# A scatter that waits for its second predecessor when the one before it has the same expert

## The chip, the cores and the metric

One core of one Trainium2 chip runs the whole program. The metric is the device time of one execution in microseconds, as the median of the runs shown. A core has five engines that run beside each other and meet at semaphores: TensorE (PE, matmuls), VectorE (DVE), ScalarE (ACT), GpSimd (POOL) and SyncE (SP, which here only issues DMAs). An indirect DMA is issued by POOL, which makes its descriptors from a list of row numbers; the data then moves on the DMA engines, and a semaphore rises by 16 when all of it has landed.

## The reference, cut to what matters

The layer is a gated attention block followed by a mixture of experts. The attention part makes `x` (1024 tokens of 256 numbers). The second part is what the change touches:

```python
h = _layernorm(x)                                   # 1024 x 256
logits = h @ router_w                               # 8 experts
top_logits, top_indices = jax.lax.top_k(logits, 2)  # 2 experts for each token
scores = softmax(top_logits)
out[token] = sum over its 2 experts e of score * (silu(g) * u) @ w2[e],  g, u = split(h[token] @ w1[e])
shared = silu(h @ w_gate) * (h @ w_up) @ w_down
x = x + tanh(g_ffn) * (out + shared)
```

So each token's row of the result gets three contributions: one from the shared expert, and one from each of its two routed experts. The two experts of a token are always different ones.

With the reference's own inputs the router gives the eight experts 273, 247, 243, 252, 258, 238, 250 and 287 of the 2048 picks (worked out with the reference's formulas on its inputs). In blocks of 128 that is 3, 2, 2, 2, 3, 2, 2 and 3 blocks, 19 in all.

## The kernel before, in words

The program first does the attention part and the shared expert, which it writes to the output in DRAM as plain rows. Beside it, it sorts the 2048 picks by expert into NB = 23 blocks of 128 slots, the most that eight experts can need. Each expert starts a new block, so an expert's last block can hold empty slots, and blocks beyond the last expert's (19 to 22 with these inputs) hold nothing but empty slots. They are computed all the same, with the last expert's weights. An empty slot's row number points at 128 spare rows behind the output, one for each partition.

Then comes the block loop, b = 0 to 22, on all engines at once:

- POOL gathers block b+4's token rows from DRAM (`gather`, L341). It can do so once PE has transposed block b+1, since there are three buffers.
- PE transposes block b+1's tokens (L1072) and block b-1's activations (L1163), runs the up and gate matmuls of block b (L1151) and the down matmuls of block b-1 (L1173, L1176), in this order in a row.
- ACT and DVE evict each step: silu (L923), the product (L738), the halves of the activations (L927, L746), and the block's result: ACT's `y_high` (L932), then DVE's `y_sum` (L752), which ends the result of a block in one of three buffers `ysb` and raises `y_ready`. While the loop runs up to block 14 or so, ACT and DVE also prepare the weights of the last experts (L795, L418, L423).
- POOL adds block b's 128 result rows to the output rows in DRAM with an indirect DMA that accumulates (L360). Below this DMA is called the scatter of block b.

Every scatter waits for the landing of the one before it (L359, semaphore `y_added`), because two accumulating DMAs on the same row would lose one of the additions. DVE's `y_sum` of block b waits for the landing of scatter b-3, whose buffer it overwrites (L751). SP waits for all scatters at the end (L313). POOL's instructions stand in the order gather(b+4), scatter(b), gather(b+5), and so on; the order on each engine is the order in which the code is written.

The block's expert number is worked out on DVE in `block_experts` (L659 to L666), long before the loop; PE, ACT and DVE read it into a register with `value_load` for each block (L1181, L919, L733).

Of the kernel before, what the change touches and what calls it, by code (L numbers as in the profile page):

```python
# [5 lines left out]
def gated_attention_moe(nc, x, xT, ctx_w, bk, small, w1, w2, wg, wu, wd, out):  # L6
    f32 = mybir.dt.float32
    i32 = mybir.dt.int32
# [3 lines left out]
    ALU = mybir.AluOpType  # L12
# [3 lines left out]
    P = 128  # L16
# [32 lines left out]
    with ctx:  # L49
# [3 lines left out]
        def sem(name):  # L53
# [109 lines left out]
        rows = sb("rows", [P, NB], i32)  # L163
        bexp = sb("bexp", [P, NB])
        bexpi = sb("bexpi", [P, NB], i32)

        sumsq_s = sb("sumsq_s", [P, 2])
        nexp_s = sb("nexp_s", [P, 2], i32)
# [52 lines left out]
        xg_in = [sem(f"xg_in{i}") for i in range(3)]  # L221
        xT_done, xh_ready, xl_ready, gate_done, up_done, silu_ready, act_ready = (
            sem(n) for n in ("xgT_done", "xh_ready", "xl_ready", "gate_done", "up_done", "silu_ready", "act_ready"))
        aT_done, ah_ready, al_ready, y_done, yhi_ready, y_ready, y_added = (
            sem(n) for n in ("aT_done", "ah_ready", "al_ready", "y_done", "yhi_ready", "y_ready", "y_added"))

        SIM_BANK = (0, 1, 3, 6)
        G_BANK, U_BANK, Y_BANK = (0, 1, 3), (2, 7, 4), (7, 4, 3)
# [31 lines left out]

        EARLY = E // 2
        NORM_SLOTS = (6, 10, 16, 21)

        def norm_bank(e):
            return bank[6 if e < EARLY else 1][:, 3 * e:3 * e + 3]
# [8 lines left out]
        @block.sync  # L274
        def _(sp):
            def raw1(e):
                if e >= 2:
                    sp.wait_ge(low1_ready, KC * (e - 1))
                sp.dma_start(stage[:, e % 2, 0:N1], w1[e]).then_inc(raw1_in[e % 2], 16)

            def raw2(e):
                sp.dma_start(stage[:, e % 2, N1:], w2[e]).then_inc(raw2_in[e % 2], 16)

            sp.dma_start(ctx_wk[0:C, :], ctx_w).then_inc(ctx_in, 16)
            for hf in range(2):
                sp.dma_start(xT_sb[:, :, hf * 512:(hf + 1) * 512], xT[hf]).then_inc(xT_in[hf], 16)
                sp.dma_start(x_sb[:, hf * HT:(hf + 1) * HT, :], x[:, hf * HT:(hf + 1) * HT, :]).then_inc(x_in[hf], 16)
            sp.dma_start(raws[:, 0:NS].rearrange("p (k f) -> p k f", k=KC), wg).then_inc(wg_in, 16)
            sp.dma_start(raws[:, NS:].rearrange("p (k f) -> p k f", k=KC), wu).then_inc(wu_in, 16)
            raw1(0)  # L290
            raw2(0)
            raw1(1)
            raw2(1)
            sp.dma_start(wd_sb[:, :, :], wd).then_inc(down_in, 16)

            sp.wait_ge(warm_ready, 1)
            sp.dma_start(h_dram[T:T + P, :], zeros).then_inc(h_out, 16)
            sp.dma_start(out[T:T + P, :], zeros).then_inc(sum_out, 16)
            for hf in range(2):
                sp.wait_ge(h_ready, HT * (hf + 1))  # L300
                sp.dma_start(h_t[:, hf * HT:(hf + 1) * HT, :], h_sb[:, hf * HT:(hf + 1) * HT, :]).then_inc(h_out, 16)
            for e in range(2, E):
                raw1(e)
                sp.wait_ge(low2_ready, e - 1)
                raw2(e)
                if e in (2, 4):
                    hf = e // 2 - 1
                    sp.wait_ge(sum_ready, HT * (hf + 1))
                    sp.dma_start(out_t[:, hf * HT:(hf + 1) * HT, :], x_sb[:, hf * HT:(hf + 1) * HT, :]).then_inc(sum_out, 16)

            sp.wait_ge(h_out, 48)
            sp.wait_ge(sum_out, 48)
            sp.wait_ge(y_added, 16 * NB)  # L313

        @block.gpsimd
        def _(pool):
# [36 lines left out]
            for b in range(NB):  # L353
                if b + 4 < NB:
                    pool.wait_ge(xT_done, b + 2)
                    gather(b + 4)
                pool.wait_ge(y_ready, b + 1)
                if b:
                    pool.wait_ge(y_added, 16 * b)  # L359
                pool.indirect_dma_start(out=out, out_offset=bass.IndirectOffsetOnAxis(ap=rows[:, b:b + 1], axis=0),  # L360
                                        in_=ysb[b % 3], in_offset=None, compute_op=ALU.add).then_inc(y_added, 16)

        @block.vector
        def _(dve):
# [294 lines left out]
            def block_experts():  # L659
                link(dve.tensor_tensor(bge[:, :, :], iota_b[:, :].unsqueeze(2).to_broadcast([P, NB, E]),  # L660
                                       bend[:, :].unsqueeze(1).to_broadcast([P, NB, E]), ALU.is_ge))
                link(dve.tensor_reduce(bexp[:, :], bge[:, :, :], AX.X, ALU.add))
                link(dve.tensor_scalar(bexp[:, :], bexp[:, :], float(E - 1), None, ALU.min))
                link(dve.tensor_copy(bexpi[:, :], bexp[:, :]))
                link(dve.tensor_tensor(bge[:, :, :], iota_e[:, :].unsqueeze(1).to_broadcast([P, NB, E]),
                                       bexp[:, :].unsqueeze(2).to_broadcast([P, NB, E]), ALU.is_equal))  # L666
# [81 lines left out]
            def y_sum(i):  # L748
                dve.wait_ge(yhi_ready, i + 1)
                if i >= 3:  # L750
                    dve.wait_ge(y_added, 16 * (i - 2))  # L751
                dve.scalar_tensor_tensor(ysb[i % 3], bank[Y_BANK[i % 3]][:, D:2 * D], y_f[:, i, 1:2], yhi[i % 3],  # L752
                                         ALU.mult, ALU.add).then_inc(y_ready, 1)

# [491 lines left out]
```

## Time and profile before

| what | value |
|---|---|
| time, median of 3 runs | 247.73 us (246.23 to 250.28) |
| the profiled execution's own time | 248.39 us |
| its span, first to last instruction | 246.7 us |
| PE busy | 217.2 us (88%) |
| DVE busy | 164.0 us (66%) |
| ACT busy | 133.7 us (54%) |
| POOL busy | 69.5 us (28%) |
| the 23 scatters on POOL | 36.1 us, 1570 ns each |

The profiled execution took 1.7 us more than its span, which is what lies around the first and last instruction, and 0.66 us more than the median. POOL's busy time in a scatter is the making of the DMA's descriptors; the DMA lands later. A rise of the busy share says little by itself: what matters is which wait ends last at each step.

### The profile page before, as it was taken

The numbers are of one execution on the slowest core, as the hardware profiler recorded it, in microseconds if no ns is written. First come the engines' busy times: TensorE is split into PE (matmuls) and PEld (weight loads), VectorE is DVE, ScalarE is ACT, GpSimd is POOL, SyncE is SP. The second block draws the span as 40 slices with busy tenths as digits, with TensorE's granted clock in tenths as the row PEclk, the third lists the DMA queues.
The fourth block names the chain that finished last, engine by engine and source line by source line (L and its number), as shares of the span: only waits on it lengthen the run. The fifth ranks groups of instructions, "written<-read, shape, count | busy, mean of one in ns | idle before, by whom it ended". The sixth has DMA issues, their size and how long they took to land.

```text
span 246.7 us, 4099 instructions
## 1 busy us (share of the span) xinstructions
PE 217.2 (88%) x1202; PEld 133.2 (54%) x1202; DVE 164.0 (66%) x477; ACT 133.7 (54%) x236; POOL 69.5 (28%) x66
## 2 busy tenths in 40 slices
PE   7985999999999567989988999989989999999930
PEld 2652344647984223458845655556656676666620
DVE  1789899956667496784386677778787855555420
ACT  2348578266910952183556786868767444444320
POOL 5000000000000000051014464774646655653322
PEclk9999599999999977999999999999999999999996
DMA  6999120020016102418055337476232243242221
GB/s 162 417 420 429 69 85 0 1 88 0 1 23 242 78 0 89 166 53 282 9 225 154 49 64 254 90 215 146 46 66 44 45 69 60 47 70 39 28 36 21
DMA packets 9094, 27.02 MB, mean 110 GB/s; under 512 B 1234, under 2 KB 4434, under 8 KB 7666
## 3 DMA queue, kind: packets, MB, share of 16 engines
q1 hardware_dynamic: 4512, 20.47, 22.3%
q0 software_dynamic: 4416, 6.03, 14.5%
q10 hardware_dynamic: 146, 0.27, 0.5%
q8 instruction: 11, 0.18, 0.4%
q14 instruction: 9, 0.07, 0.1%
HBM read 21.39 MB, written 5.37 MB: 109 GB/s over the span
## 4 chain that ended last, share of the span: by engine, by line
PE 60%; DVE 20%; DMA 6%; ACT 6%; issue 5%; POOLq 1%; DVEq 0%; ACTq 0%
PE bank L1151 19%; PE bank L1118 11%; PE bank L1173 7%; DMA out_rows<-early,rows 6%; PE bank L1163 3%; PE bank L1176 3%; PE bank L1102 2%; PE bank L964 2%; PE bank L1103 2%; PE bank L1104 2%; DVE wsl L517 2%; DVE early L577 2%; PE bank L1033 1%; PE bank L1072 1%; DVE mid L474 1%
## 5 line engine op out<-in xcount | busy, mean ns | idle before, releaser
L341 POOL DMA_INDIRECT mid<-h_rows,rows x23 | 29.8, 1297 | 122.8 <-DVE rows L676 101.4
L1151 PE MATMUL bank<-w1h,mid 128*128 x184 | 58.5, 379 | 0.0
L360 POOL DMA_INDIRECT out_rows<-early,rows x23 | 36.1, 1570 | 49.2 <-DVE early L752 43.2
L1151 PE MATMUL bank<-w1l,mid 128*128 x92 | 34.9, 379 | 0.0
L795 ACT ACTIVATE w1h<-stage,wscale 128x1024 f16<-128x1024 f32 x16 | 18.0, 1139 | 22.8 <-DVE wscale L406 22.8
L1118 PE MATMUL bank<-wd_sb,early 128*128 128x256 f32 x128 | 29.1, 382 | 0.8 <-DVE early L577 0.8
L1102 PE MATMUL bank<-hTh,wsh 128*128 128x512 f16 x64 | 25.5, 399 | 4.1 <-DVE early L577 3.3
L1151 PEld LDWEIGHTS bank<-w1h,mid 128*128 128x128 f16 x184 | 18.1, 98 | 18.9
L932 ACT ACTIVATE early<-bank,y_f 128x256 f32<-128x256 f32 x23 | 10.9, 474 | 30.4 <-PE bank L1176 30.4
L1118 PEld LDWEIGHTS bank<-wd_sb,early 128*128 128x128 f32 x128 | 23.9, 190 | 4.4 <-DVE early L577 1.3
L1103 PE MATMUL bank<-hTl,wsh 128*128 128x512 f16 x64 | 25.4, 396 | 0.0
L1104 PE MATMUL bank<-hTh,wsl 128*128 128x512 f16 x64 | 25.1, 393 | 0.0
L738 DVE SCALAR_TENSOR_TENSOR xT_sb<-bank,act_e,sg 128x512 f32<-128x512 f32 x23 | 17.2, 747 | 10.1 <-PE bank L1151 10.0
L1173 PE MATMUL bank<-w2h,early 128*128 x92 | 21.7, 274 | 1.5 <-DVE early L746 1.5
L923 ACT ACTIVATE sg<-bank,silu_e 128x512 f32<-128x512 f32 x23 | 15.8, 688 | 12.6 <-PE bank L1151 12.6
L1173 PE MATMUL bank<-w2l,early 128*128 x92 | 21.7, 273 | 0.0
L418 DVE SCALAR_TENSOR_TENSOR w1l<-stage,wscale,w1h 128x1024 f16<-128x1024 f32 x16 | 20.3, 1276 | 0.0
L752 DVE SCALAR_TENSOR_TENSOR early<-bank,y_f,early 128x256 f32<-128x256 f32 x23 | 11.1, 483 | 13.4 <-ACT early L932 13.4
L680 DVE SCALAR_TENSOR_TENSOR mid<-bank,mid 128x256 f16<-128x256 f32 x23 | 9.7, 423 | 11.1 <-ACT mid L873 11.1
L746 DVE SCALAR_TENSOR_TENSOR early<-early,bank 128x512 f16<-128x512 f16 x23 | 15.7, 683 | 1.9 <-ACT early L927 1.1
L785 ACT ACTIVATE w1h<-stage 128x1024 f16<-128x1024 f32 x16 | 16.8, 1050 | 0.0
L964 PE MATMUL bank<-warm 128*128 128x512 bf16 x43 | 15.2, 526 | 1.3 <-DVE warm L438 1.3
(187 smaller groups left out, 351.1 us busy)
## 6 DMA issues: line engine op xcount, KB each, us to landing
stage<-in_w SPq DMA_DIRECT2D x8, 1024.0 KB, 4.8
stage<-in_w SPq DMA_DIRECT2D x8, 512.0 KB, 4.0
xT_sb<-in_xT SPq DMA_DIRECT2D x2, 512.0 KB, 6.4
x_sb<-in_x SPq DMA_DIRECT2D x2, 512.0 KB, 7.1
w1l<-in_wg SPq DMA_DIRECT2D x1, 1024.0 KB, 9.6
w1l<-in_wu SPq DMA_DIRECT2D x1, 1024.0 KB, 11.5
wd_sb<-in_wd SPq DMA_DIRECT2D x1, 1024.0 KB, 19.3
h_rows<-xT_sb SPq DMA_DIRECT2D x2, 512.0 KB, 2.6
```

Source lines behind the costliest of these rows:

```text
L341: pool.indirect_dma_start(out=xg[b % 3], out_offset=None, in_=h_dram, in_offset=bass.IndirectOffsetOnAxis(ap=rows[:, b:b + 1], axis=0)).th ...
L360: pool.indirect_dma_start(out=out, out_offset=bass.IndirectOffsetOnAxis(ap=rows[:, b:b + 1], axis=0), in_=ysb[b % 3], in_offset=None, comp ...
L418: dve.scalar_tensor_tensor(w1l[:, e, k, :], stage[:, e % 2, k * F2:(k + 1) * F2], wscale[:, e, 0:1], w1h[:, e, k, :], ALU.mult, ALU.subtra ...
L738: dve.scalar_tensor_tensor(act[:, :], bank[2][:, :], act_e[:, bass.ds(e, 1)], sg, ALU.mult, ALU.mult).then_inc(act_ready, 1)
L795: se.activation(w1h[:, e, k, :], stage[:, e % 2, k * F2:(k + 1) * F2], ACT.Copy, scale=wscale[:, e, 0:1]).then_inc(high1_ready, 1)
L964: pe.matmul(bank[b][:, :], warm[:, 0:P], warm[:, :], start=True, stop=True)
L1102: pe.matmul(b[:, :], wh_, hTh[:, k, cols], start=(k == 0), stop=False)
L1103: pe.matmul(b[:, :], wh_, hTl[:, k, cols], start=False, stop=False)
L1104: last = pe.matmul(b[:, :], wl_, hTh[:, k, cols], start=False, stop=(k == KC - 1))
L1118: last = pe.matmul(bank[Y_BANK[n_down % 3]][:, 0:D], saT[:, m, c * P:(c + 1) * P], wd_sb[:, m, :], start=(m == 0), stop=(m == SC - 1))
L1151: last = pe.matmul(bank[(0, 2)[side]][:, :], x_[s][:, k * P:(k + 1) * P], w_[:, bass.ds(e, 1), k, side * F:(side + 1) * F].rearrange("p a ...
L1173: pe.matmul(y[:, 0:D], aTh[:, c * P:(c + 1) * P], w_[:, bass.ds(e, 1), c, :].rearrange("p a d -> p (a d)"), start=(c == 0 and w_ is w2h), ...
```

## The change

`block_experts` gets three more DVE instructions. They make an integer for each block from 1 on: 16 if its expert differs from the block before it or if it is a padding block (expert number 8 before it is cut to 7), and 0 otherwise. The single semaphore `y_added` becomes two, one for even and one for odd blocks. From block 3 on POOL loads that integer into a register and waits for the preceding scatter's count less 16 plus the register: that is the preceding scatter's landing if the integer is 16, and nothing new if it is 0. Then it raises a semaphore that nobody waits for, waits for the second predecessor's landing, and issues the scatter as before. `y_sum` and SP wait for the same landings as before under the new names.

```diff
@@ SBUF and semaphores
+        apart = sb("apart", [P, NB])
+        aparti = sb("aparti", [P, NB], i32)
...
+        y_added = [sem(f"y_added{i}") for i in range(2)]
+        rows_free = sem("rows_free")
...
+        def landed(b):
+
+            return 16 * (b // 2 + 1)
@@ SP
-            sp.wait_ge(y_added, 16 * NB)
+            for b in (NB - 2, NB - 1):
+                sp.wait_ge(y_added[b % 2], landed(b))
@@ POOL
                 if b + 4 < NB:
                     pool.wait_ge(xT_done, b + 2)
                     gather(b + 4)
+                if b >= 3:
+                    other = pool.value_load(aparti[0:1, b:b + 1], min_val=0, max_val=16)
+                    pool.wait_ge(y_added[(b - 1) % 2], other + (landed(b - 1) - 16))
+                    pool.sem_inc(rows_free, 1)
+                elif b:
+                    pool.wait_ge(y_added[b - 1], 16)
+                if b >= 2:
+                    pool.wait_ge(y_added[b % 2], landed(b - 2))
                 pool.wait_ge(y_ready, b + 1)
-                if b:
-                    pool.wait_ge(y_added, 16 * b)
                 pool.indirect_dma_start(out=out, ...,
-                                        in_=ysb[b % 3], in_offset=None, compute_op=ALU.add).then_inc(y_added, 16)
+                                        in_=ysb[b % 3], in_offset=None, compute_op=ALU.add).then_inc(y_added[b % 2], 16)
@@ DVE, block_experts
                 link(dve.tensor_reduce(bexp[:, :], bge[:, :, :], AX.X, ALU.add))
+                link(dve.tensor_tensor(apart[:, 1:NB], bexp[:, 1:NB], bexp[:, 0:NB - 1], ALU.not_equal))
+                link(dve.scalar_tensor_tensor(apart[:, 1:NB], bexp[:, 1:NB], float(E) - 0.5, apart[:, 1:NB], ALU.is_gt, ALU.max))
+                link(dve.tensor_scalar(aparti[:, 1:NB], apart[:, 1:NB], 16.0, None, ALU.mult))
                 link(dve.tensor_scalar(bexp[:, :], bexp[:, :], float(E - 1), None, ALU.min))
@@ DVE, y_sum
-                    dve.wait_ge(y_added, 16 * (i - 2))
+                    dve.wait_ge(y_added[(i - 3) % 2], landed(i - 3))
```

With these inputs the blocks' experts are 0 0 0 1 1 2 2 3 3 4 4 4 5 5 6 6 7 7 7 and four times 8 (padding). From block 3 on the integer is 0 for blocks 4, 6, 8, 10, 11, 13, 15, 17 and 18, and 16 for 3, 5, 7, 9, 12, 14, 16 and for 19 to 22.

The rows of POOL at the end of the loop, before the change (`h_rows` is the DRAM copy of the tokens, `early` holds `ysb`, and the bracket names the semaphores that the row waits for):

```order
L341 DMA mid<-h_rows,rows 128x256 [waits xgT_done]
L360 DMA out_rows<-early,rows 1152x256 [waits y_added,y_ready]
L341 DMA mid<-h_rows,rows 128x256 [waits xgT_done]
L360 DMA out_rows<-early,rows 1152x256 [waits y_added,y_ready] x5
L49 UNCONDITIONAL_BRANCH
```

The same place with the change, from block 18's scatter to that of block 20:

```order
L350 DMA mid<-h_rows,rows 128x256 [waits xgT_done]
L367 TENSOR_LOAD aparti
L367 ISA x2
L368 REGISTER_ALU
L375 DMA out_rows<-early,rows 1152x256 [waits y_added1,y_ready,y_added0]
L367 TENSOR_LOAD aparti
L367 ISA x2
L368 REGISTER_ALU
L375 DMA out_rows<-early,rows 1152x256 [waits y_added0,y_ready,y_added1]
L367 TENSOR_LOAD aparti
L367 ISA x2
L368 REGISTER_ALU
```

Each scatter from block 3 on now has a register load, its two register instructions and an addition ahead of it, behind the gather; nothing changes places with anything else.

The rows of DVE in `block_experts`, before the change (`xT_sb` holds the scratch `bge`):

```order
L662 TENSOR_REDUCE bexp<-xT_sb 128x23 [waits dve_step]
L663 TENSOR_SCALAR bexp<-bexp 128x23 [waits dve_step]
L664 CAST bexpi<-bexp 128x23 [waits dve_step]
L665 TENSOR_TENSOR xT_sb<-iota_e,bexp 128x184 [waits dve_step]
L577 SCALAR_TENSOR_TENSOR early<-bank,up_f,mid 128x512 [waits ssilu_ready,dve_step]
```

And with it:

```order
L677 TENSOR_REDUCE bexp<-xT_sb 128x23 [waits dve_step]
L678 TENSOR_TENSOR apart<-bexp 128x22 [waits dve_step]
L679 SCALAR_TENSOR_TENSOR apart<-bexp,apart 128x22 [waits dve_step]
L680 TENSOR_SCALAR aparti<-apart 128x22 [waits dve_step]
L681 TENSOR_SCALAR bexp<-bexp 128x23 [waits dve_step]
L682 CAST bexpi<-bexp 128x23 [waits dve_step]
L683 TENSOR_TENSOR xT_sb<-iota_e,bexp 128x184 [waits dve_step]
L592 SCALAR_TENSOR_TENSOR early<-bank,up_f,mid 128x512 [waits ssilu_ready,dve_step]
```

Three small instructions, each waiting for the one before it, stand between the count of the blocks' experts and its cut to 7; all that follows is later by them.

## Rows read from the trace of the kernel before

**Rows 1.** Span and mean granted TensorE clock of the core.
```profile
core 0: 246.7 us, clock 0.964
```

**Rows 2.** Busy time by stretch: us, PE, PEld, DVE, ACT, POOL, PEclk, DMA share, GB/s.
```profile
123.00:184.00 61.00, 56.05 (x350) 34.39 (x349) 46.38 (x113) 44.54 (x79) 32.07 (x21) 1.00 0.50 132
184.00:229.00 45.00, 44.69 (x292) 28.98 (x291) 27.68 (x53) 22.29 (x42) 24.71 (x18) 1.00 0.31 51
229.00:247.00 18.00, 7.47 (x55) 5.10 (x53) 4.60 (x9) 3.26 (x6) 4.62 (x3) 0.87 0.26 29
```

**Rows 3.** Chain of waits, its end: start us, us, what (POOLq: POOL's sequencer).
```profile
231.71 3.88 DMA out_rows<-early,rows
...
235.61 0.02 POOLq L359
235.63 0.71 issue
236.34 3.72 DMA out_rows<-early,rows
```

**Rows 4.** Who waited for whom, POOL's scatters: us in total, times, longest us.
```profile
POOL out_rows L360 <- DVE early L752: 43.2, 21, 5.4
...
POOL out_rows L360 <- DMA out_rows<-early,rows: 6.0, 2, 3.1
```

**Rows 5.** The instructions of the scatter's line: time from start to landing.
```profile
DMA to landing us min/median/max: 3.5/3.8/4.2
```

**Rows 6.** Timeline of POOL: start, us, what [idle before <-what ended it].
```profile
179.48 1.57 POOL L360 DMA_INDIRECT out_rows<-early,rows  x1 [0.96 <-DVE early L752]
...
218.31 1.57 POOL L360 DMA_INDIRECT out_rows<-early,rows  x1 [1.69 <-DVE early L752]
220.18 0.99 POOL L341 DMA_INDIRECT mid<-h_rows,rows  x1 [0.31 <-issue]
222.86 1.58 POOL L360 DMA_INDIRECT out_rows<-early,rows  x1 [1.69 <-DVE early L752]
227.40 1.56 POOL L360 DMA_INDIRECT out_rows<-early,rows  x1 [2.96 <-DVE early L752]
...
240.81 1.54 POOL L360 DMA_INDIRECT out_rows<-early,rows  x1 [2.93 <-DMA out_rows<-early,rows]
```

**Rows 7.** Timeline of DVE, the ends of blocks 9 and 18 to 22.
```profile
178.71 0.48 DVE L752 SCALAR_TENSOR_TENSOR early<-bank,y_f,early 128x256 f32<-128x256 f32 x1 [0.20 <-ACT early L932]
...
221.59 0.48 DVE L752 SCALAR_TENSOR_TENSOR early<-bank,y_f,early 128x256 f32<-128x256 f32 x1 [0.74 <-ACT early L932]
226.15 0.48 DVE L752 SCALAR_TENSOR_TENSOR early<-bank,y_f,early 128x256 f32<-128x256 f32 x1 [0.74 <-ACT early L932]
230.70 0.48 DVE L752 SCALAR_TENSOR_TENSOR early<-bank,y_f,early 128x256 f32<-128x256 f32 x1 [0.74 <-ACT early L932]
235.04 0.48 DVE L752 SCALAR_TENSOR_TENSOR early<-bank,y_f,early 128x256 f32<-128x256 f32 x1 [0.75 <-ACT early L932]
238.51 0.48 DVE L752 SCALAR_TENSOR_TENSOR early<-bank,y_f,early 128x256 f32<-128x256 f32 x1 [2.22 <-ACT early L932]
```

**Rows 8.** Register loads of the block's expert: duration ns min/median/max, first, last start.
```profile
L733 DVEq TENSOR_LOAD <-bexpi x23: 299/304/557, 122.8 to 230.7; - x23
L733 DVEq FUSED_REGOPS  x23: 190/190/206, 123.4 to 231.1; - x23
...
L919 ACTq TENSOR_LOAD <-bexpi x23: 272/278/872, 120.2 to 230.2; - x23
```

**Rows 9.** Timeline of DVE at block_experts and the instruction behind it.
```profile
100.59 0.18 DVE L663 TENSOR_SCALAR bexp<-bexp 128x23 f32<-128x23 f32 x1
100.81 0.18 DVE L664 CAST bexpi<-bexp 128x23 int32<-128x23 f32 x1
...
102.85 0.75 DVE L577 SCALAR_TENSOR_TENSOR early<-bank,up_f,mid 128x512 f32<-128x512 f32 x1 [1.49 <-ACT mid L913]
```

**Rows 10.** SP's last wait, for all the scatters: when it ended.
```profile
L313 SPq EVENT_SEMAPHORE  x1: 28/28/28, 244.5 to 244.5; - x1
```

More of the change, by code:

```diff
@@ L223, in gated_attention_moe @@
             sem(n) for n in ("xgT_done", "xh_ready", "xl_ready", "gate_done", "up_done", "silu_ready", "act_ready"))
-        aT_done, ah_ready, al_ready, y_done, yhi_ready, y_ready, y_added = (
-            sem(n) for n in ("aT_done", "ah_ready", "al_ready", "y_done", "yhi_ready", "y_ready", "y_added"))
+        aT_done, ah_ready, al_ready, y_done, yhi_ready, y_ready = (
+            sem(n) for n in ("aT_done", "ah_ready", "al_ready", "y_done", "yhi_ready", "y_ready"))
+        y_added = [sem(f"y_added{i}") for i in range(2)]
+        rows_free = sem("rows_free")
         SIM_BANK = (0, 1, 3, 6)
```

## The prediction

> **What bounds the kernel now.** I read the busy time by stretch first. The block loop runs from about 123 us to the end. From 184 to 229 us PE is busy 44.69 of 45 us at the full clock, so PE alone sets the pace there; from 123 to 184 us PE, DVE and ACT share it, with POOL busy 32.07 of 61 us; from 229 us on nearly everything is idle [rows 2]. The span ends at 246.7 us [rows 1]. So POOL, whose waits the change touches, could only matter where something waits for a scatter: in DVE's reuse of the result buffers three blocks later, or at the very end.
>
> The table of waits settles the first. POOL's scatters waited 21 times for DVE's `y_sum` (43.2 us) and only twice for the landing of the scatter before (6.0 us) [rows 4]. The chain of waits shows where these two are: the last two scatters, at 236.34 and 240.81 us, each begin 0.75 us after the landing of the one before (231.71 + 3.88 = 235.59, then 236.34; 236.34 + 3.72 = 240.06, then 240.81) [rows 3, 6]. SP's wait for all scatters ends at 244.5 us [rows 10], and the span 2.2 us later. The end is thus set by three scatters in a row, not by the last `y_sum`, which ends at 238.51 + 0.48 = 238.99 us [rows 7].
>
> A scatter that waits for `y_sum` alone begins 0.29 us after it (178.71 + 0.48 = 179.19, then 179.48) [rows 6, 7]. Block 18's begins 0.79 us after it (221.59 + 0.48 = 222.07, then 222.86) and block 19's 0.77 us (226.63, then 227.40), though the table names DVE for them [rows 6, 7]. With the median landing time of 3.8 us [rows 5] scatter 17 at 218.31 landed at 222.1, within hundredths of that `y_sum`. So in the stretch that PE sets, the landing costs these scatters another 0.5 us: 3.8 plus 0.75 is 4.55, and PE's pace is 226.15 - 221.59 = 4.56 us a block [rows 7]. The two chains run neck and neck, and this is the one place where the change frees something.
>
> **The change part by part.**
>
> *Three DVE instructions.* One such step takes 100.81 - 100.59 = 0.22 us from start to start, so three take 0.66 us. The next instruction that someone waits for, at 102.85 us, comes after 1.49 us of idle time that ACT ended [rows 9]. The cost is nothing, with 0.83 us of cover left; without the cover it would be at most 0.66 us.
>
> *Twenty register loads on POOL.* The trace has none on POOL. The nearest rows are the same load on other engines: 304 ns and 190 ns for the first instruction behind it on DVE, at the median; the longest load was 872 ns on ACT [rows 8]. That bounds a load by 0 (the sequencer can do it while POOL still makes descriptors) and about 872 + 206 = 1.08 us; I take 304 + 190 = 0.49 us, the typical case of the same operation from the same memory. It stands behind the gather and ahead of the scatter's waits. In the stretch that PE sets, POOL idles 1.69 us there in each block, of which 0.29 us is the start of the scatter itself, so 1.4 us is free; where DVE and ACT take part the tightest row leaves 0.96 us [rows 6], with 28.9 us idle in the whole stretch [rows 2]. The cost is nothing at 0.49 us. At 1.08 us a tight block's scatter would be a few tenths late, and nobody waits for that scatter before the third block behind it.
>
> The Trainium skill speaks against this step. Its page "Runtime: NRT & Kernel Launch", section "The ~15µs preamble/postamble breakdown", puts register loads from HBM at about 1.3 us, one round trip to memory for a few words. By that figure a load and its 0.19 us would be 1.49 us, 0.09 us over the free 1.4 us in each of seven blocks, an estimate of 0.6 us on the time. The rows of this kernel, loads from on-chip memory, do not bear that figure out at 0.30 us.
>
> *The wait of a block with the same expert.* Nine blocks, the last of them 17 and 18, now wait for their second predecessor, which landed some 4 us before. What each gains is only the 0.5 us above, where it has it. Carried to the end: scatter 18 begins at 222.07 + 0.29 = 222.36 instead of 222.86, and lands near 226.1. Block 19 is padding and waits for it: the landing lets it go at 226.1 + 0.75 = 226.85, its `y_sum` at 226.63 + 0.29 = 226.92, so it begins at 226.9 instead of 227.40. Block 20 is padding: its `y_sum` allows 231.18 + 0.29 = 231.47 and the landing 226.9 + 3.8 + 0.75 = 231.45, so it begins at 231.47 instead of 231.71. Block 21 begins at 231.47 + 3.88 + 0.75 = 236.10, and block 22 at 240.57 instead of 240.81 [rows 3, 6, 7]. The gain at the end is 0.24 us.
>
> *The waits of padding blocks.* The two waits that set the end stand ahead of blocks 21 and 22. Both are padding, and a padding block keeps waiting for its predecessor. The change leaves that wait as it is and puts the register instructions, an increment and another wait, already met, around it. One such wait took 0.02 us on POOL's sequencer [rows 3]. Three extra instructions bound the cost from 0 (done before the landing) to 0.19 us each, the price of the register instruction [rows 8], so 0 to 0.57 us a block. I take 0.06 us, three times the nearest row, for each of the two blocks: 0.12 us.
>
> *The rest.* Two semaphores in place of one change no condition of `y_sum`; SP waits once more, for a scatter that landed 4 us before.
>
> The sum is 0.66 us hidden, 20 loads hidden, minus 0.24 and plus 0.12, so -0.12 us: 248.39 - 0.12 = 248.27 us for that execution. It lay 0.66 us above the median of its three runs, 247.73, so in terms of the median I expect 247.6 us.
>
> **The rivals.**
>
> *The end gets free too.* If the end's two waits went, by padding blocks not being held back, the last scatter would begin at 238.99 + 0.29 = 239.28 instead of 240.81, and the time would be 1.5 us less: 246.2 us. For it speaks that the waits do set the end; against it the line of the diff that sets padding to 16, and the count of 19 filled blocks. It would still be within 2%. Chance 0.05.
>
> *POOL becomes the bound.* A register load on POOL could cost far more than on DVE. POOL's own work in a block at PE's pace is a scatter, a gather and their starts, 1.57 + 0.99 + 0.31 + 0.29 = 3.16 us of 4.56 us [rows 6]. From 1.4 us a load on, each block would be late by the rest, and the lateness adds up over the seven blocks that still gather there (12 to 18); it is not made up at the end, where scatters wait for each other anyway. A load of 2.2 us gives 0.8 x 7 = 5.6 us and about 253.2 us, slower by 2.2%. For it speaks that POOL's loads do not show in the trace; against it that the longest load of the other engines is 0.87 us. Chance 0.03.
>
> *The extra instructions outweigh the gain.* With the upper bounds, 0.57 us at each of the last two blocks, and the DVE cover gone, the time would be 1.14 + 0.66 - 0.24 = 1.6 us more, 249.3 us. Against it stand the 0.02 us of a wait and the 0.83 us of cover. Chance 0.10.
>
> *A larger gain in the loop.* If earlier landings shortened the loop itself, the time would fall by more than 2%, below 242.8 us. But the only waiter inside the loop, `y_sum`, never waited for a landing: its idle time is ended by ACT [rows 7]. Chance 0.02.
>
> **How the numbers follow.** My forecast, no change within a few tenths of a microsecond, has a chance of 0.80. Two per cent, about what a measurement of this kernel can tell from no change, is 5 us. Only the second rival passes it on one side and the last on the other, so faster 0.02, same 0.95, slower 0.03. The known bounds give 246.2 to 249.3 us. Since the three runs of the kernel before spread from 246.23 to 250.28 us around the same work, a median can move by half a microsecond on either side of this, so the range is 245.7 to 249.8 us.
>
> **What would show it.** In the profile after, the two waits of POOL for a landing must remain, for the last two scatters, at about 236.1 and 240.6 us, each starting 0.75 to 0.9 us after the landing before it. Scatters 13, 15, 17 and 18 should begin 0.3 us after their `y_sum`, scatters 19 and 20 some 0.3 to 0.5 us earlier than now. POOL's register loads should take 0.3 us or so, and PE's stretch from 184 to 229 us should be as full as before. I am wrong if the loads take over 1.4 us, if the last scatter begins before 240 us, if the gap between a landing and the next padding scatter grows past 1.3 us, or if the first blocks start later because of `block_experts`.

## The result, and the profile after

The kernel after took 251.07 us (median; 250.51 to 251.18, four runs), the kernel before beside it 248.88 us (246.23 to 250.28, four runs): a ratio of 1.0161 with an interval of 1.0102 to 1.022. That is slower, by 1 to 2.2%, and above the forecast's range of 245.7 to 249.8 us. One thing is needed to read every time here: the executions of most of these kernels fall on levels a little over 2 us apart, the ratios leave out runs more than 1.5% above a kernel's own fastest (here the 250.03 and 250.28 us of before), and so they can compare unlike mixes of levels; kernels are therefore compared below level by level as well.

The profiled execution took 251.18 us. Its span, beside [rows 1]:

```profile
core 0: 249.4 us, clock 0.959
```

The span grew by 2.7 us. It can be cut at three marks: the first gather, the last `y_sum`, the last scatter.

| | before | after | difference |
|---|---|---|---|
| start to the first gather | 105.79 | 107.56 | +1.77 |
| to the end of the last `y_sum` | 133.20 | 133.27 | +0.07 |
| to the start of the last scatter | 1.82 | 2.59 | +0.77 |
| to the end of the span (landing, SP) | 5.89 | 5.98 | +0.09 |

Two thirds of the time are lost before the loop, where no scatter exists yet; the rest lies in the one gap that the prediction worked on. The loop itself did not move: PE's full stretch is as full as in [rows 2].

**The part before the loop.** Busy time by stretch, first of before, then of after (us, PE, PEld, DVE, ACT, POOL, PEclk, DMA share, GB/s; the last line of after is the loop's stretch, for [rows 2]):

```profile
96.00:99.40 3.40, 1.59 (x9) 0.71 (x8) 1.42 (x2) 1.72 (x3) 0.00 (x0) 1.00 0.72 258
99.40:102.80 3.40, 3.40 (x18) 1.53 (x16) 1.83 (x6) 0.69 (x1) 0.00 (x0) 1.00 0.54 205
```

```profile
96.00:99.40 3.40, 1.59 (x9) 0.70 (x8) 1.36 (x2) 1.72 (x3) 0.00 (x0) 1.00 0.69 251
99.40:102.80 3.40, 3.40 (x10) 1.22 (x10) 2.44 (x9) 0.00 (x0) 0.00 (x0) 0.50 0.60 211
184.00:229.00 45.00, 44.65 (x297) 29.49 (x296) 28.55 (x57) 22.68 (x43) 23.12 (x18) 1.00 0.35 57
```

From 96.0 to 99.4 us the two are alike: PE is busy 1.59 of 3.40 us at the full clock. Then PE works without a gap in both, at 2.4 GHz (1.00) with 18 matmuls before, and at 1.2 GHz (0.50) with 10 matmuls after. Both profiles have two such half-clock stretches shortly before (they begin at 85.4 and 92.2 us before, 85.7 and 92.6 us after); after has this third one, and its work is late by about half of 3.4 us. DVE's rows say that the three new instructions did not bring it about. The timeline of DVE in after (start, us, what [idle before <-what ended it]), to be put beside [rows 9]:

```profile
100.66 0.18 DVE L678 TENSOR_TENSOR apart<-bexp 128x22 f32<-128x22 f32 x1
...
101.31 0.18 DVE L681 TENSOR_SCALAR bexp<-bexp 128x23 f32<-128x23 f32 x1
...
104.60 0.75 DVE L592 SCALAR_TENSOR_TENSOR early<-bank,up_f,mid 128x512 f32<-128x512 f32 x1 [2.52 <-ACT mid L931]
```

The first of them starts at 100.66 us, 1.3 us after the clock had fallen. They take 101.31 - 100.66 = 0.65 us, and the next instruction still waits 2.52 us for ACT.

**The part at the end.** POOL's waits in after, beside [rows 4] (us in total, times, longest us):

```profile
POOL out_rows L375 <- DVE early L770: 33.8, 15, 5.5
POOL out_rows L375 <- DMA out_rows<-early,rows: 16.6, 6, 3.7
```

By the profile's count POOL now waits six times for the landing of a scatter, not twice, though the change was to take such waits away. The chain of waits shows what a wait now costs, for block 18, which may run free, and for its padding successors (start us, us, what):

```profile
223.39 0.49 DVE early L770
223.88 0.02 issue
223.91 0.02 POOLq L374
223.93 0.53 issue
224.45 0.23 POOLq L367
224.68 3.80 DMA out_rows<-early,rows
228.47 0.02 issue
228.50 0.02 POOLq L369
228.52 0.08 issue
228.59 0.02 POOLq L374
228.61 0.52 issue
229.13 0.23 POOLq L367
229.36 3.73 DMA out_rows<-early,rows
...
238.57 3.66 DMA out_rows<-early,rows
242.23 0.02 issue
242.25 0.02 POOLq L369
242.27 0.41 issue
242.67 0.02 POOLq L374
242.69 0.51 issue
```

Scatter 18's `y_sum` ends at 223.88 us and its DMA starts at 224.68, 0.80 us later. The prediction had 0.29 us there. Between them stands L374, the wait for `y_ready`, as an instruction of its own, and after it 0.53 us pass before the sequencer's next instruction (L367, the register load of the block behind) and 0.23 us more before the DMA starts. Scatter 19 starts 229.36 - 228.47 = 0.89 us after the landing of 18: the same, with another 0.10 us from L369, the increment with the register's wait, to L374. At the last scatter that piece is 0.43 us long, and the wait costs 243.42 - 242.23 = 1.19 us instead of the 0.75 us of [rows 3].

The register loads are as cheap as forecast (POOL's instructions of L367: ns min/median/max, first to last start):

```profile
L367 POOLq TENSOR_LOAD <-aparti x20: 282/288/504, 145.8 to 238.3; - x20
L367 POOLq FUSED_REGOPS  x20: 147/153/175, 146.3 to 238.7; - x20
```

### The profile page after: what moved, and what is told of

Read it like the earlier page. It is cut to its first block, busy times and chain, and to the rows that moved or that the text cites. A ratio compares the mean times of both kernels' runs of the same rounds, so it can differ in the third digit from the quotient of the medians.

```text
span 249.4 us, 4202 instructions
## 1 busy us (share of the span) xinstructions
PE 218.1 (87%) x1201; PEld 133.3 (53%) x1202; DVE 164.4 (66%) x480; ACT 133.7 (54%) x236; POOL 65.6 (26%) x66
## 4 chain that ended last, share of the span: by engine, by line
PE 55%; DVE 19%; DMA 12%; issue 5%; ACT 5%; POOLq 1%; DVEq 0%; ACTq 0%
PE bank L1169 16%; DMA out_rows<-early,rows 12%; PE bank L1136 11%; PE bank L1191 5%; PE bank L1181 3%; PE bank L1120 3%; PE bank L1194 3%; PE bank L1121 3%; PE bank L1122 2%; PE bank L982 2%; DVE wsl L532 2%; DVE early L592 2%; PE bank L1051 1%; DVE mid L489 1%; DVE xT_sb L756 1%
## 5 line engine op out<-in xcount | busy, mean ns | idle before, releaser
L350 POOL DMA_INDIRECT mid<-h_rows,rows x23 | 25.9, 1127 | 124.6 <-DVE rows L694 103.2
L1120 PE MATMUL bank<-hTh,wsh 128*128 128x512 f16 x64 | 26.4, 412 | 4.1 <-DVE early L592 3.3
L1121 PE MATMUL bank<-hTl,wsh 128*128 128x512 f16 x64 | 26.3, 410 | 0.0
L1122 PE MATMUL bank<-hTh,wsl 128*128 128x512 f16 x64 | 25.9, 404 | 0.0
L756 DVE SCALAR_TENSOR_TENSOR xT_sb<-bank,act_e,sg 128x512 f32<-128x512 f32 x23 | 17.2, 749 | 10.3 <-PE bank L1169 10.2
L1181 PE MATMUL bank<-ident,xT_sb 128*128 128x128 f32 x92 | 14.3, 278 | 1.9 <-DVE xT_sb L756 1.8
```

What stands on the lines that cost most here:

```text
L350: pool.indirect_dma_start(out=xg[b % 3], out_offset=None, in_=h_dram, in_offset=bass.IndirectOffsetOnAxis(ap=rows[:, b:b + 1], axis=0)).th ...
L756: dve.scalar_tensor_tensor(act[:, :], bank[2][:, :], act_e[:, bass.ds(e, 1)], sg, ALU.mult, ALU.mult).then_inc(act_ready, 1)
L1120: pe.matmul(b[:, :], wh_, hTh[:, k, cols], start=(k == 0), stop=False)
L1121: pe.matmul(b[:, :], wh_, hTl[:, k, cols], start=False, stop=False)
L1122: last = pe.matmul(b[:, :], wl_, hTh[:, k, cols], start=False, stop=(k == KC - 1))
L1181: last = pe.transpose(bank[6][:, c * P:(c + 1) * P], act[:, c * P:(c + 1) * P], ident[:, :])
```

## The experiments

The quoted expectations call the two theories A and B. **Theory A**, formed from the profiles above: the change costs what its waits ahead of the scatter cost, some tenths of a microsecond at the end, because of where the waits for `y_ready` and for the predecessor stand; the 1.77 us before the loop is a matter of the clock that any of these kernels can meet. **Theory B** is each time the rival which that text names. Four of the kernels were run on two occasions.

The table cuts each span at the same marks. (Before the loop: start to first gather; loop: to the end of the last `y_sum`; tail: to the start of the last scatter.) What follows the last scatter is 5.7 to 6.0 us everywhere.

| kernel | before the loop | loop | tail | time, median (range) | ratio to before |
|---|---|---|---|---|---|
| before | 105.79 | 133.20 | 1.82 | | |
| changed (after, e0, f0) | 107.56, 105.30, 109.42 | 133.27, 133.18, 133.20 | 2.59, 2.41, 2.47 | 248.61 (246.05–250.84), 249.21 (247.07–258.20) | 1.0029 [0.9989, 1.0069], 1.0025 [0.9981, 1.0069] |
| e1 `y_ready` on the DMA | 105.29 | 133.20 | 1.81 | 248.24 (247.76–250.31) | 1.0081 [1.0038, 1.0123] |
| e2 DVE steps only | 105.69 | 133.20 | 1.35 | 248.56 (245.10–250.55) | 0.9928 [0.9872, 0.9984] |
| e3, f3 before, other order | 105.41, 105.35 | 133.18, 133.15 | 1.01, 1.40 | 247.33 (245.21–249.53), 249.41 (245.26–250.58) | 1.0003 [0.9965, 1.0042], none |
| e4, f1 no increment | 107.68, 107.70 | 133.19, 133.23 | 1.13, 1.44 | 248.95 (245.18–253.34), 249.42 (245.83–250.57) | 1.0017 [0.9957, 1.0078], 0.9951 [0.9904, 0.9998] |
| e5 arrangement only | 108.02 | 133.67 | 4.37 | 252.20 (250.29–253.66) | 1.0204 [1.0098, 1.031] |
| e6, f2 padding free too | 108.16, 107.83 | 133.19, 133.28 | 0.28, 0.28 | 248.99 (246.71–255.51), 248.57 (246.24–250.21) | 1.0079 [1.0006, 1.0152], 0.9971 [0.9927, 1.0014] |
| e7 always waits | 103.20 | 133.17 | 4.49 | 253.17 (248.58–255.45) | 1.0172 [0.9995, 1.0349] |

The loop is 133.2 us in all but one. All that the change can do is in the tail.

**The changed kernel again** (e0, and f0 on a later occasion), no edit.

> The changed kernel once more, nothing edited. Theory A: of the 2.7 us between the two profiled spans 1.75 us came from one more stretch of half TensorE clock (99.4 to 102.8 us), which began before the first changed instruction ran and has nothing to do with the change, and about 0.8 us from the end, where the last scatter began 2.59 us after the last y_sum in place of 1.82. Then the time here falls nearer to the kernel before, by 0.6 to 1.2 us above it in fast runs, whenever both have the same clock stretches, and the last scatter again begins 2.4 to 2.7 us after the last y_sum. Theory B: the clock stretch follows from the change. Then it is there again, the first gather begins at 107.5 us, and the time is 2.5 to 4 us above the kernel before.

> The changed kernel beside the three versions of this call and the kernel before, all on one chip. Times come in levels about 2.2 us apart, one for each stretch of half TensorE clock between 80 and 105 us, so versions are compared level by level and by the time from the first gather to the end of the span. Theory A: the changed kernel costs 0.5 to 1.1 us by either measure, and takes the top level no more often than the kernel before. Theory B: it takes the top level in nearly all runs, so that the clock stretch does belong to it.

e0 was profiled with its first gather at 105.30 us, where before had it, and a tail of 2.41 us, as after. So the 1.77 us did not come back and the tail did. Level by level, before has medians of 245.28, 247.40 and 249.70 us beside e0 (4, 15 and 16 runs), the changed kernel 246.28, 248.51 and 250.75 us (2, 6 and 4 runs): 1.0, 1.1 and 1.05 us more on each. On f0's occasion the levels are less clear. Before's runs fall into two groups with medians of 248.04 and 250.14 us (17 and 12 runs); the changed kernel's lower group has 248.73 us (7 runs), 0.7 us more, and its upper five, 250.51 to 258.20 us, lie too far apart to compare. By levels the price of the change is thus 0.7 to 1.1 us. The changed kernel's runs lay on the top level 4 times of 4 at first, then 4 of 12 and about 5 of 12; those of before 2 of 4, 16 of 35, 17 of 23 and 12 of 29. f0, with more half-clock stretches before the loop than any other profile, has the same loop and a tail of 2.47 us.

**The wait for `y_ready` written ahead of the one for the second predecessor** (e1). In all these kernels the DMA instruction carries that constant wait which the code writes first; the later ones become instructions of their own ahead of it. So here it carries `y_ready`:

```diff
+                pool.wait_ge(y_ready, b + 1)
                 if b >= 2:
                     pool.wait_ge(y_added[b % 2], landed(b - 2))
-                pool.wait_ge(y_ready, b + 1)
```

> The changed kernel with the wait for y_ready written ahead of the wait for the second predecessor, so that y_ready is the wait that the scatter's DMA instruction itself carries, as in the kernel before, and the landing the one that stands alone before it. Theory A: what the change costs is that POOL's sequencer works on the DMA instruction for half a microsecond only after y_ready. Then free scatters begin 0.28 us after their y_sum in place of 0.80, blocks 18 to 20 each 0.3 to 0.5 us earlier than in the changed kernel, the last scatter 1.8 to 2.2 us after the last y_sum, and the time is 0.4 to 0.8 us below the changed kernel. Theory B: the register load and the increment are the cost. Then the scatters keep 0.80 us and 2.6 us and the time is that of the changed kernel.

DVE's and POOL's timelines around scatter 18:

```profile
221.10 0.48 DVE L770 SCALAR_TENSOR_TENSOR early<-bank,y_f,early 128x256 f32<-128x256 f32 x1 [0.74 <-ACT early L950]
```

```profile
221.86 1.58 POOL L375 DMA_INDIRECT out_rows<-early,rows  x1 [1.70 <-DVE early L770]
```

221.86 - 221.58 = 0.28 us, where the changed kernel takes 0.80. The landing is followed by the next scatter after 0.85 to 0.89 us, at the last 1.19 us, as in after. The tail fell from 2.4 to 2.6 us to 1.81 us, and the levels that it met stand at 247.99 and 250.13 us, 0.5 and 0.6 us below the changed kernel's in e0. So about half the price measured there is the order in which two waits are written. Its ratio of 1.0081 misleads: none of its runs met the lowest level.

**Before with the three DVE instructions alone** (e2):

```diff
                 link(dve.tensor_reduce(bexp[:, :], bge[:, :, :], AX.X, ALU.add))
+                link(dve.tensor_tensor(apart[:, 1:NB], ...))
+                link(dve.scalar_tensor_tensor(apart[:, 1:NB], ...))
+                link(dve.tensor_scalar(aparti[:, 1:NB], ...))
```

> The kernel before plus the three DVE instructions in block_experts alone; POOL is untouched. Theory A: they are hidden (0.7 us under 1.5 us of idle time), and the time is the kernel before's within 0.3%, with the first gather at 105.8 or 107.6 us depending on clock stretches that lie ahead of them. Theory B: they delay the loop. Then the first gather is at 107.5 us in place of 105.8 with the same clock stretches as the kernel before, and the time is 1.7 us (0.7%) above it.

The first gather is at 105.69 us, before's at 105.79; its levels are before's to 0.1 us. The steps are hidden, as forecast. POOL's code here is that of before, so its tail of 1.35 us against 1.82 us shows how much that tail varies between executions of the same waits. Scatter 18 shows it too:

```profile
221.50 0.48 DVE L757 SCALAR_TENSOR_TENSOR early<-bank,y_f,early 128x256 f32<-128x256 f32 x1 [0.74 <-ACT early L937]
```

```profile
222.27 1.58 POOL L362 DMA_INDIRECT out_rows<-early,rows  x1 [1.66 <-DVE early L757]
```

It starts 222.27 - 221.98 = 0.29 us after its `y_sum`, where [rows 6] and [rows 7] had 0.79 us. The half microsecond that the change was to free is not there in this execution.

**Before with its two waits in the other order** (e3, f3):

```diff
-                pool.wait_ge(y_ready, b + 1)
                 if b:
                     pool.wait_ge(y_added, 16 * b)
+                pool.wait_ge(y_ready, b + 1)
```

> The kernel before with its two waits in front of a scatter in the other order: the preceding scatter's landing first, then y_ready; no register, no second semaphore, no DVE instruction. Theory A (the place of y_ready's wait costs half a microsecond): free scatters begin 0.8 us after their y_sum in place of 0.28, the last scatter 2.0 to 2.4 us after the last y_sum in place of 1.82, and the time is 0.2 to 0.6 us above the kernel before. Theory B (the order of the two waits makes no difference): 0.28 us and 1.8 us, and the same time.

> The kernel before with its two waits in the other order, so that the landing is what the scatter's DMA itself waits for, once more. Theory A: a scatter follows a landing in 0.27 us in place of 0.75, which at the end, where landings set the pace, gives 0.3 to 0.8 us from the first gather to the end of the span and level by level. Theory B: the same half microsecond is paid behind y_ready, and the time is that of the kernel before within 0.2 us.

The two roles changed places: a scatter starts 0.27 us after the landing it waits for (0.75 us in before) and 0.76 to 0.80 us after its `y_sum` if that comes last. This is what the theory needs: the wait that the DMA carries is the cheap one, whichever it is. But the tail came out at 1.01 us, where the text for e3 expected 2.0 to 2.4, and the time not 0.2 to 0.6 us above before, so both numbers missed. A scatter that waits for a landing needs 3.8 + 0.27 = 4.07 us here, less than PE's 4.56 us, so the chain runs early. It even makes up for a slow landing. The scatters of blocks 15, 16, 17 and 22 on POOL's timeline:

```profile
209.02 1.57 POOL L360 DMA_INDIRECT out_rows<-early,rows  x1 [1.22 <-DMA out_rows<-early,rows]
214.72 1.58 POOL L360 DMA_INDIRECT out_rows<-early,rows  x1 [2.84 <-DMA out_rows<-early,rows]
218.74 1.57 POOL L360 DMA_INDIRECT out_rows<-early,rows  x1 [1.15 <-DMA out_rows<-early,rows]
...
239.60 1.54 POOL L360 DMA_INDIRECT out_rows<-early,rows  x1 [2.21 <-DMA out_rows<-early,rows]
```

214.72 - 0.27 - 209.02 = 5.43 us for one landing, and the last scatter is still earlier than in before. Whether the swap gains time stays open. The tails of e3 and f3, 1.01 and 1.40 us, are 0.4 to 0.8 us shorter than before's 1.82 us but not both shorter than e2's 1.35 us; the levels are 0 to 0.2 us under before's in e3, and the upper group 0.5 us under in f3 (249.64 us, 4 runs).

**The increment and the addition gone** (e4, f1), with `y_ready` on the DMA as in e1: DVE works the whole count into the integer, with a table `base` that POOL makes early.

```diff
-                    other = pool.value_load(aparti[0:1, b:b + 1], min_val=0, max_val=16)
-                    pool.wait_ge(y_added[(b - 1) % 2], other + (landed(b - 1) - 16))
-                    pool.sem_inc(rows_free, 1)
+                    other = pool.value_load(aparti[0:1, b:b + 1], min_val=16, max_val=16 * NB)
+                pool.wait_ge(y_ready, b + 1)
+                if b >= 3:
+                    pool.wait_ge(y_added[(b - 1) % 2], other)
...
-                pool.wait_ge(y_ready, b + 1)
```

> The kernel of the run before with y_ready on the scatter's DMA (free scatters at 0.28 us, landing to next scatter 0.85 to 0.89 us, the last one 1.19 us), now without the increment of the semaphore and without the register addition, whose constant DVE adds instead. Theory A: the increment and the addition are what is left of the cost at the end: landing to next scatter falls to 0.75 to 0.80 us, also for the last scatter, which then begins 1.2 to 1.6 us after the last y_sum, and the time level by level is 0.4 to 0.6 us below that run and equal to the kernel before. Theory B: the wait on a register is slow by itself: 0.85 and 1.19 us stay, and so does the time.

> The change with y_ready on the scatter's DMA and without increment and addition, once more. Theory A: what the change meant to give is worth a few tenths once its waits cost nothing: from the first gather to the end 0.2 to 0.9 us less than the kernel before, and 0.2 to 0.6 us less level by level. Theory B: nothing, within 0.2 us of the kernel before.

A landing is followed by the next scatter after 0.74 to 0.78 us, at the end too, where e1 took 0.85 to 0.89 and 1.19. The last landing and the last scatter of e4, on the chain of waits and on POOL's timeline:

```profile
237.79 3.48 DMA out_rows<-early,rows
241.26 0.03 POOLq L376
241.29 0.49 issue
```

```profile
242.00 1.54 POOL L377 DMA_INDIRECT out_rows<-early,rows  x1 [2.67 <-DMA out_rows<-early,rows]
```

The piece of 0.41 us from L369 to L374 is gone. The tail is 1.13 and 1.44 us, 0.4 to 0.7 us under e1's. The increment and the addition went together, so which of them costs how much is not told apart. In this form the relief of same-expert blocks is worth a few tenths of a microsecond or nothing: the tails of before and e2 are 1.82 and 1.35 us, and f1's two groups of runs (247.55 and 249.88 us) are 0.5 and 0.3 us under before's.

**The arrangement without the relief** (e5): constant waits, always for the predecessor.

```diff
                 if b >= 2:
                     pool.wait_ge(y_added[b % 2], landed(b - 2))
+                if b:
+                    pool.wait_ge(y_added[(b - 1) % 2], landed(b - 1))
                 pool.wait_ge(y_ready, b + 1)
```

(and no load, register wait or increment; the three DVE instructions stay).

> Two semaphores and the three waits of the changed kernel in an order that leaves both the preceding landing and y_ready standing alone ahead of the scatter's DMA, which itself carries only the long met landing of the second predecessor. All waits are on constants: no register load, no increment, and every block still waits for its predecessor. The three DVE instructions stay. Theory A (the arrangement of the waits costs the time): scatters begin 0.76 to 0.82 us after y_sum, 0.77 to 0.82 us after a landing, the last one 2.0 to 2.4 us after the last y_sum, and the time level by level is 0.4 to 0.8 us above the kernel before. Theory B (the register instructions cost it): as the kernel before, the last scatter 1.2 to 1.8 us after the last y_sum.

**The changed kernel with its integer always 16** (e7):

```diff
-                link(dve.tensor_scalar(aparti[:, 1:NB], apart[:, 1:NB], 16.0, None, ALU.mult))
+                link(dve.tensor_scalar(aparti[:, 1:NB], apart[:, 1:NB], 0.0, 16.0, ALU.mult, ALU.add))
```

> The changed kernel with the register always 16: all its instructions, but every block waits for its predecessor as before. Theory A: the relief of blocks with the same expert is worth little, since the chain is caught again at block 19; the last scatter begins 2.5 to 3.2 us after the last y_sum and the time level by level is 0 to 0.6 us above the changed kernel. Theory B: the relief carries the end; without it the scatters, 0.89 + 3.8 = 4.7 us apart against PE's 4.56, fall behind by 0.13 us a block over ten blocks and the time is over 1 us above the changed kernel.

Both came out far slower than the tenths of A: tails of 4.37 and 4.49 us. POOL's timelines show it, first e5 from block 11 to 14, then e7 from block 17 on:

```profile
193.66 2.63 POOL L371 DMA_INDIRECT out_rows<-early,rows  x1 [2.24 <-issue]
199.36 1.58 POOL L371 DMA_INDIRECT out_rows<-early,rows  x1 [1.78 <-DMA out_rows<-early,rows]
205.03 1.57 POOL L371 DMA_INDIRECT out_rows<-early,rows  x1 [2.79 <-DMA out_rows<-early,rows]
209.60 1.58 POOL L371 DMA_INDIRECT out_rows<-early,rows  x1 [1.72 <-issue]
```

```profile
217.92 1.57 POOL L375 DMA_INDIRECT out_rows<-early,rows  x1 [1.76 <-DMA out_rows<-early,rows]
222.61 1.58 POOL L375 DMA_INDIRECT out_rows<-early,rows  x1 [1.83 <-DMA out_rows<-early,rows]
...
240.86 1.54 POOL L375 DMA_INDIRECT out_rows<-early,rows  x1 [3.33 <-issue]
```

In e5 two landings in a row took 4.9 us (193.66 to 199.36, and to 205.03, less 0.75 to 0.8 each). Chained scatters need 3.8 + 0.78 = 4.58 us a block and PE gives them 4.56, so the lateness stays to the end. In e7 the step is 222.61 - 217.92 = 4.69 us, and a lateness grows, as its theory B said. It does not start from nothing, though: one landing of 5.42 us, scatter 12's, had put e7 1.8 us behind at once. In the changed kernel itself one landing took 5.68 us, and the relief made it good:

```profile
211.01 1.57 POOL L375 DMA_INDIRECT out_rows<-early,rows  x1 [1.57 <-DVE early L770]
217.58 1.58 POOL L375 DMA_INDIRECT out_rows<-early,rows  x1 [3.71 <-DMA out_rows<-early,rows]
220.76 1.57 POOL L375 DMA_INDIRECT out_rows<-early,rows  x1 [0.31 <-issue]
224.68 1.58 POOL L375 DMA_INDIRECT out_rows<-early,rows  x1 [1.05 <-DVE early L770]
```

Blocks 15 to 18: 16 is 2.82 us behind its `y_sum`, 17 may go at once, 18 is again at its 0.80 us. So the relief works, and in this arrangement it is needed: without it the tail is 2 us longer, most of it a slow landing that is not made good.

**Padding blocks let go too** (e6, f2): e4's form, the integer 16 only where two blocks that hold tokens differ in expert. So that padding blocks in a row may overlap, there are twice the spare rows, used by even and odd blocks in turn, cleared by two more DMAs.

```diff
-                link(dve.scalar_tensor_tensor(apart[:, 1:NB], bexp[:, 1:NB], float(E) - 0.5, apart[:, 1:NB], ALU.is_gt, ALU.max))
+                link(dve.scalar_tensor_tensor(apart[:, 1:NB], bexp[:, 1:NB], float(E) - 0.5, apart[:, 1:NB], ALU.is_lt, ALU.mult))
...
-            pool.iota(row_of[:, :], [[1, 1]], base=0, channel_multiplier=1, ...)
+            pool.iota(row_of[:, :], [[0, (NB + 1) // 2], [P, 2]], base=0, channel_multiplier=1, ...)
```

> The run without the increment, and padding blocks no longer wait for their predecessor: the spare rows are doubled, odd blocks' empty slots use the second set, so two blocks in a row never share a spare row, and the register is 16 only where two filled blocks differ in expert. Theory A (the end is set by waits of padding blocks on landings): scatters 19 to 22 begin 0.28 to 0.35 us after their y_sum, the last one too, and the time level by level is 1.0 to 1.5 us below the kernel before. Theory B: overlapping scatters land later, by as much as was gained, and the time stays within 0.3 us of the kernel before.

> The version whose padding blocks do not wait either, once more. Theory A: its last scatter begins 0.28 us after the last y_sum, and level by level it is 0.8 to 1.3 us below the kernel before, the best of all. Theory B: the two more DMAs and the larger tables at the start give that back, and it is within 0.3 us of the kernel before.

The last `y_sum` and the last scatter of f2:

```profile
240.63 0.48 DVE L773 SCALAR_TENSOR_TENSOR early<-bank,y_f,early 128x256 f32<-128x256 f32 x1 [2.26 <-ACT early L953]
```

```profile
241.39 1.54 POOL L378 DMA_INDIRECT out_rows<-early,rows  x1 [1.97 <-DMA out_rows<-early,rows]
```

241.39 - 241.11 = 0.28 us (the row names a DMA, but the latest landing it waits for is scatter 20's, which began 7.9 us earlier): no scatter waits for another at the end any more, and the tail is 1.1 to 1.5 us shorter than in before and e2. It is the shortest of all from the first gather on, 139.2 and 139.4 us against 140.9 us. The ratios, 1.0079 on the first occasion and 0.9971 on the second, do not tell it from before. By levels it seems to gain. The profiled executions of e6 and f2, 249.13 and 248.95 us, have their first gather at 108.16 and 107.83 us, as late as after's, so they belong to the upper group of runs. The medians of that group are 249.13 and 248.95 us (9 runs, leaving aside one of 255.51 us, and 7 runs) against 249.87 and 250.14 us of before on the same occasions (17 and 12 runs), 0.7 and 1.2 us less. That these groups match rests on one profile each, so the gain in time is likely, not shown.

## Why the prediction was wrong, step by step

**The gain at the end, -0.24 us: the step that failed first.** It let scatter 18 start 0.29 us after its `y_sum`, as free scatters of before do. That delay belongs to a `y_ready` wait that the DMA instruction carries. In the changed kernel the DMA carries the long-met landing of the second predecessor, and `y_ready` stands alone ahead of it: 0.80 us in after, 0.28 us in e1, which differs in nothing else. The rows of POOL ahead of the prediction already showed it: the last name in the bracket changed from `y_ready` to a landing. The 0.75 us that the prediction read from before's profile as the price of a landing is the price of any wait that stands alone; e3 swapped the two. The 0.51 us per free scatter ate the 0.5 us that the relief was to give, and e2, where scatter 18 starts at 0.29 us with before's waits, shows that not every execution has those 0.5 us to give.

The Trainium skill, "Perfetto Trace Analysis", section "DMA Instruction — SWDGE (GPSIMD)", draws such a DMA as decoded first and then put into a wait queue in which it waits for its semaphores, and section "Identifying Dependency Chains" says that the further conditions of an instruction that waits on several engines can become separate instructions ahead of it. The runs agree: 0.27 to 0.29 us after a wait that the DMA carries, 0.74 to 0.83 us after one that stands alone ahead of it, whichever semaphore it was.

**The padding blocks' waits, +0.06 us each: mis-sized.** The wait, increment and addition cost 0.10 us at an ordinary scatter (0.85 to 0.89 against 0.74 to 0.78 in e4) and 0.44 us at the last (1.19 against 0.75); why the last one pays more stays open. That is within the bound of 0.57 us each, but the 0.12 us of the sum was too small, and the rival of the extra instructions, given 0.10, was nearer than the forecast. Taken together the tail rose by 0.6 to 0.8 us over that of the first profile, where the sum had it fall by 0.12 (before's own tail came out at 1.35 us in e2); by levels the kernel lost 0.7 to 1.1 us.

**The range.** It let the median move by half a microsecond. The three times of before that stood there, 246.23, 247.73 and 250.28 us, are three levels, and four runs of after all fell on the top one. Before met the top level in 47 of 91 runs, the changed kernel in 13 of 28, so the level isn't the change's doing, and with more runs the changed kernel's medians were 248.61 and 249.21 us (e0, f0), inside the range. That the time lay above the range was thus in part bad luck; the forecast's small gain was wrong all the same. The half-clock time between 80 and 105 us goes with the level, though not strictly. It is 3.4 us in e7, with the first gather at 103.20 us; 6.8 us in before, e1, e2, e3 and f3, at 105.29 to 105.79 us; 10.2 us in after, e4, f1, f2, e5 and e6, at 107.56 to 108.16 us. But e0 and f0 have 10.2 us too, at 105.30 and 109.42 us. Of the 2.2 us between the medians 0.7 to 1.1 us is the change, the rest the levels met. What decides the level of an execution, and why it was the top one four times of four, stays open.

**What held.** The three DVE instructions cost nothing (e2). The loads with their register instruction took 0.288 + 0.153 = 0.44 us, where 0.49 was taken, and hid in POOL's idle time. The 1.3 us that the Trainium skill, "Runtime: NRT & Kernel Launch", section "The ~15µs preamble/postamble breakdown", has for register loads from HBM was not reached by these from on-chip memory, 0.504 us at most. PE's stretch stayed full. The waits for landings stayed at the last scatters and set the end, and letting padding go took the tail to 1.1 to 1.5 us under before's and e2's, where that rival had 1.5 us.

## What to carry to other kernels

Of several waits ahead of an indirect DMA, see to it that the instruction itself carries the one that is met last in the critical stretch (here the constant wait written first): in these runs the half microsecond between such a lone wait and the DMA then ran beside the wait instead of following the release. In the loop of before the swap alone, e3, gained no time that can be told from the spread of its tail. Before pricing a relief by a delay read from the old kernel, ask which instruction carried that wait, and whether it still does. And where the runs shown already lie some per mille apart in steps, forecast the steps: a change of a few tenths is read from marks inside the profile (first gather, last result, last scatter), not from a median.

## What the runs showed of the hardware

- A wait carried by a GpSimd indirect DMA is followed by its start after 0.27 to 0.29 us, a wait that stands alone ahead of it after 0.74 to 0.83 us.
- The landing of an accumulating scatter of 128 rows of 1 KB took 3.5 to 4.4 us, with a median of 3.7 to 3.8 us in every profile, but single ones took 4.6 to 5.7 us, in after, e0, e3, e5, e7 and f3; before's profile, with 4.2 us at most, showed none of these. What delays them stays open. In e5 a chain whose step was as long as the pace around it (4.58 against 4.56 us) did not make up for two such landings, in e3 one with a step of 4.07 us did in three blocks.
- Before and after had the same PE work from 96.0 to 99.4 us, 1.59 us, and the granted clock from there to 102.8 us was 1.00 in the one and 0.50 in the other.
